# A two-layer transformer kernel with experts: gates, one norm, dense-part steps and the operand order of a down product changed

**Profile.** The page is one execution under the profiler, slowest core; times in us unless marked ns, Lnnn a source line. Parts: engine busy times, 40 slices in busy tenths (PEclk is TensorE's granted clock), DMA queues, the critical chain, the costliest instruction groups (busy, mean ns, idle before and its releaser), DMA issues. The chain is left out here.

```text
span 675.6 us, 13236 instructions
## 1 busy us (share of the span) xinstructions
PE 608.6 (90%) x4814; PEld 497.2 (74%) x4814; DVE 484.6 (72%) x948; ACT 350.1 (52%) x613; POOL 302.4 (45%) x366
## 2 busy tenths in 40 slices
PE   6759998899999989999699889798997999999994
PEld 5546776678888768778466667587785988989983
DVE  5976877785665676585686786647994888888882
ACT  3344564445545445634558664345663556656661
POOL 4821310144443455353426341010556677777744
PEclk9878999989999999999999999898997999999998
DMA  8437000000000000000700001097476676776740
GB/s 291 130 114 314 2 3 3 1 1 1 1 1 0 1 1 0 1 1 2 281 18 2 2 4 49 1 371 259 151 273 208 216 214 180 190 212 179 192 117 7
DMA packets 23373, 67.51 MB, mean 100 GB/s; under 512 B 5179, under 2 KB 10075, under 8 KB 22797
## 3 DMA queue, kind: packets, MB, share of 16 engines
q0 software_dynamic: 9952, 31.01, 15.8%
q1 hardware_dynamic: 13357, 35.65, 15.0%
HBM read 50.70 MB, written 16.66 MB: 100 GB/s over the span
## 5 line engine op out<-in xcount | busy, mean ns | idle before, releaser
L1270 PE MATMUL psum<-hT_split,wgu_split 128*128 128x512 f32 x408 | 103.6, 404 | 1.6 <-issue 1.3
L1270 PEld LDWEIGHTS psum<-hT_split,wgu_split 128*128 128x128 f32 x408 | 76.4, 192 | 18.6 <-issue 2.4
L2129 POOL TENSOR_TENSOR wgu_split<-expert_weights,wgu_split 128x512 fp32r<-128x512 f32 (+1 forms) x34 | 44.0, 1294 | 85.5 <-ACT wgu_split L1519 85.5
L1483 ACT ACTIVATE arena<-psum 128x768 f32<-128x768 f32 x64 | 51.5, 809 | 50.3 <-PE psum L1216 49.9
L1372 PE MATMUL psum<-down_wide_high,hidden_split 128*128 128x320 f32 x322 | 75.7, 320 | 0.2 <-DVE hidden_split L1995 0.2
L1401 ACT ACTIVATE arena<-psum 96x1024 bf16<-96x1024 bf16 (+4 forms) x80 | 61.3, 814 | 24.0 <-PE psum L1157 15.0
L1750 DVE TENSOR_REDUCE arena<-psum 128x2 f32<-128x512 f32 (+1 forms) x96 | 61.0, 683 | 16.1 <-PE psum L1185 16.0
L1287 PE MATMUL psum<-wd_split,hidden_split 128*128 128x256 f32 (+1 forms) x408 | 59.1, 295 | 1.5 <-DVE hidden_split L1869 1.5
L1235 PE MATMUL psum<-arena 128*32 128x256 f32 (+1 forms) x1024 | 50.0, 337 | 7.6 <-ACT arena L1483 5.7
L1287 PEld LDWEIGHTS psum<-wd_split,hidden_split 128*128 128x128 f32 (+1 forms) x408 | 52.9, 191 | 2.9 <-issue 1.5
L1372 PEld LDWEIGHTS psum<-down_wide_high,hidden_split 128*128 128x128 f32 x322 | 52.8, 189 | 0.5 <-issue 0.5
(11 more groups left out here) (217 smaller groups left out, 1499.4 us busy)
## 6 DMA issues: line engine op xcount, KB each, us to landing
expert_weights<-in_wgu SPq DMA_DIRECT2D x1, 4224.0 KB, 14.0
lora_rows_dram<-lora_rows_out SPq DMA_DIRECT2D x8, 512.0 KB, 5.4
lora_b<-in_wb SPq DMA_DIRECT2D x8, 448.0 KB, 4.7
gate_rows_dram<-base_rows_out SPq DMA_DIRECT2D x8, 448.0 KB, 5.0
up_rows_dram<-base_rows_out SPq DMA_DIRECT2D x7, 448.0 KB, 2.9
expert_weights<-in_wmod SPq DMA_DIRECT2D x6, 512.0 KB, 6.6
expert_weights<-in_wd SPq DMA_DIRECT2D x1, 2176.0 KB, 18.8
expert_weights<-in_wbase SPq DMA_DIRECT2D x1, 1792.0 KB, 9.0
```

Source lines behind the costliest of these rows:

```text
L1270: last = mm(pb, wgs[:, n % 2, w, c, int(kind == "u"), :], hTs[:, d, c, :], start=t == 0, stop=t == len(terms) - 1)
L1483: nc.scalar.activation(pr[n % 4], src, ACT.Exp, scale=SCALE).then_inc(done[kind], 1)
L2129: gp.tensor_tensor(wgs[:, n % 2, 1, :, :, 0:nr], wgu0[:, :, :, i * P:i * P + nr], wgs[:, n % 2, 0, :, :, 0:nr].bitcast(F32), ALU.subtract)\
```

**Starting point.**

| | us |
|---|---|
| median of 3 runs | 677.64 (677.41 to 680.07) |
| profiled execution | 677.39, span 675.6 |
| PE / DVE / ACT / POOL busy | 608.6 / 484.6 / 350.1 / 302.4 |

**Computes.**

```python
for layer in (0, 1):
    mod = (silu(c) @ wmod).reshape(4, 6, 1, 256)
    sa, ca, ga, sb, cb, gb = (mod[:, i] for i in range(6))
    ga, gb = (sign(g) * maximum(abs(g), 0.25) for g in (ga, gb))
    x = x + ga * attention(layernorm(x) * (1 + ca) + sa)   # 16 heads of 16, causal; layer 0 has 4 KV heads
    x = x + gb * ffn(layernorm(x) * (1 + cb) + sb)

def ffn0(x):   # 8 experts of 176, top 2 by softmax, and a shared one of 704 with a sigmoid gate
    out = sum_e combine[:, e] * ((silu(x @ gate_e.T) * (x @ up_e.T)) @ down_e.T)
    return out + sigmoid(x @ shared_gate.T) * shared(x)

def ffn1(x):   # dense base of 896, and per expert LoRA of rank 64 on gate, up and down; top 2 of 8
    for e in range(8):
        g = x @ base_gate + x @ gate_A[e] @ gate_B[e] * 0.25
        u = x @ base_up + x @ up_A[e] @ up_B[e] * 0.25
        h = silu(g) * u
        out += we * (h @ base_down + h @ down_A[e] @ down_B[e] * 0.25)
```

**Patch.** Four things change. (1) Layer 0's modulation for the gates (`mt 0 1`) is worked out behind the first maxima of batch 1, and the maxima's DMA goes before the gates' ones. (2) Batch 2's norm stands ahead of batch 1's first maxima and its transposes right behind the first `T`. (3) In feed-forward 0's down product the weights become the stationary operand (2 x 3 matmuls of 512 token columns, where there were 4 x 3 of 256 feature columns), so that the sum stands transposed in PSUM; ScalarE copies it to `sumT` (`dy`), PE transposes it back (`dt`), and the residual reads that. The second half's `dt` and residuals go behind layer 1's first `T`. (4) In the dense part of feed-forward 1, `sD` moves behind `sl`, `sb` behind the second block's inputs, the stores of LoRA rows move ahead of those of up rows, the loads of expert numbers on PE move into the last base products, and the first doubling of gathered rows ahead of the wait for the base rows.

```diff
@@ -78,7 +78,7 @@
 
 ORDER = [
     [
-        'mx 1 7; mx 1 8; norm 2; xT 2; norm 3; mx 1 9',
+        'xT 2; mx 1 7; mx 1 8; norm 3; mx 1 9',
         '',
         'mx 1 10',
         '',
@@ -336,6 +336,14 @@
             b, u = g // units, g % units
             if b < B:
                 job("T", L, b, u, banks=[u % 2 * 2, u % 2 * 2 + 1])
+                if L == 1 and g == 0:
+                    for b2 in (2, 3):
+                        job("dt", 0, b2, banks=[4 - b2 % 2])
+                    for b2 in (2, 3):
+                        job("res", b2, banks=[])
+                    job("rezero", banks=[])
+                    for b2 in (2, 3):
+                        job("rs", b2, banks=[])
                 beside(L, b, u, True)
             if g and u % 2 == 0:
                 b2, q2 = (g - 2) // units, (g - 2) % units // 2
@@ -375,8 +383,8 @@
         tile(2, [("rt", L, 3)], [("sB", 2)], [("oh",), ("sA", 0)])
         tile(3, [("rk",)], [("sB", 3), ("sA", 1)], [("r2",), ("hs1", 3)])
         tile(4, [("r3",), ("sA", 2)], [("sB", 4), ("sA", 3)], [("r4",), ("sA", 4)])
-        tile(5, [("r5",), ("sA", 5)], [("sB", 5), ("sA", 6)], [("sD",)])
-        tile(6, [("sl",)], [("sB", 6), ("sb",)])
+        tile(5, [("r5",), ("sA", 5)], [("sB", 5), ("sA", 6)], [])
+        tile(6, [("sl",), ("sD",)], [("sB", 6)])
         tile(7, [("sB", 7)], [])
         job("bu", 6, banks=pair())
         job("bu", 7, banks=pair())
@@ -426,6 +434,7 @@
         gate_product(0)
         up_product(0)
         inputs(1)
+        job("sb", banks=[])
         job("warm", 1, banks=[4])
         gate_sum(0)
         up_sum(0)
@@ -491,14 +500,14 @@
         stack(0, 0, j)
         for kind in ("rope", "copies"):
             job(kind, 0, 1, j, banks=[])
-    job("mt", 0, 1)
     for i in range(3):
         maxima(0, 0, 4 * i, 4 * i + 4)
         job("mod", 1, i)
     values(0, 1)
     listed(0, "stq 1 0 0; stq 1 0 1; stk 1 0 0; stq 1 1 0; stq 1 1 1; stk 1 1 0")
     job("mT", 0, 0)
-    listed(0, "mx 1 0; mx 1 4; mx 1 5; mx 1 6")
+    listed(0, "norm 2; mx 1 0; mx 1 4; mx 1 5; mx 1 6")
+    job("mt", 0, 1, banks=[5])
     for half in range(2):
         job("mt", 1, half, banks=[6 + half])
     for L in range(2):
@@ -519,6 +528,8 @@
                         job("w0", n + 2, banks=[])
                     job("wb", h, i)
                     if n == HC0:
+                        for b in (0, 1):
+                            job("dt", 0, b, banks=[3 + b])
                         for b in (0, 1):
                             job("res", b, banks=[])
                     if n == 0:
@@ -546,11 +557,7 @@
                     job("wT", L, 2)
                     job("wT", L, 3)
                 job("dn0", h, HC0 - 1, banks=[3, 4])
-            for b in (2, 3):
-                job("res", b, banks=[])
-            job("rezero", banks=[])
-            for b in (2, 3):
-                job("rs", b, banks=[])
+                job("dy", h, banks=[])
         else:
             dense_tiles()
             expert_blocks()
@@ -772,6 +779,7 @@
         qkr, at = carve(arena, at, (2, 2 * NH, HD))
         rot, at = carve(arena, at, (2 * NH, HD))
         rot2, at = carve(arena, at, (2, 2 * NH, HD))
+        sumT, _ = carve(arena, at, (DC, 2 * S))
         aT, at = carve(arena, at, (2, DC, S))
         rs, at = carve(arena, at, (S,))
 
@@ -1052,9 +1060,9 @@
                     sp.dma_start(qT[stacked(L, b)][NPART * HD + part:NPART * HD + part + 1, :, :],
                                  mT[NH * part:NH * (part + 1), slot(L, b), :]).then_inc(max_rows_landed, 16)
 
+            move_maxima(0, 0)
             save_gates(0)
             spread_gates(0)
-            move_maxima(0, 0)
             save_gates(1)
             after_pe(sp, "mt", (1, 1))
             load("wgu0", wgu0)
@@ -1064,7 +1072,7 @@
             move_maxima(1, 0)
 
             after_pe(sp, "dn0", (1, HC0 - 1))
-            after(sp, "dn0", (1,))
+            after(sp, "dt", (0, B - 1))
             after(sp, "op", (0, B - 1))
             spread_gates(1)
             load("wbase1", wbase1)
@@ -1083,15 +1091,13 @@
                     store_lora(sp, 0)
                 sp.dma_start(acc[b * S:(b + 1) * S, :].rearrange("(j p) d -> p j d", p=P),
                              x[:, b * TB:(b + 1) * TB, :]).then_inc(x_stored, 16)
-            for t in range(NT - 2):
-                if t:
-                    store_lora(sp, t)
+            for t in range(NT):
                 store_base(sp, "bg", t)
-                store_base(sp, "bu", t)
-                load_lora_b(t + 2)
-            for t in (NT - 2, NT - 1):
-                store_lora(sp, t)
-                store_base(sp, "bg", t)
+                if t + 1 < NT:
+                    store_lora(sp, t + 1)
+                if t < NT - 2:
+                    store_base(sp, "bu", t)
+                    load_lora_b(t + 2)
             for t in (NT - 2, NT - 1):
                 store_base(sp, "bu", t)
             sp.wait_ge(x_stored, 16 * B)
@@ -1114,6 +1120,7 @@
             def load_expert(i):
                 expert[i % 4] = nc.tensor.value_load(block_e[0:1, i:i + 1], min_val=0, max_val=E - 1)
 
+            first_experts = [("bg", (7,)), ("bu", (6,)), ("bu", (7,))]
             for n, (kind, key, banks) in enumerate(jobs):
                 if not banks:
                     continue
@@ -1121,6 +1128,9 @@
 
                     after(pe, k, kk)
                 pb = pt[:, banks[0], :]
+                if kind in ("bg", "xd", "bu") and (kind, key) in first_experts:
+                    pe.wait_ge(expert_ready, 1)
+                    load_expert(first_experts.index((kind, key)))
                 if kind == "mod":
                     L, i = key
                     pe.wait_ge(silu_ready, L + 1)
@@ -1282,13 +1292,21 @@
                     pe.wait_ge(d0lo_ready, n + 1)
                     pe.wait_ge(h0lo_ready, n + 1)
 
-                    for t in range(2 * TB):
+                    for c in range(DC):
                         for a, (w, d) in enumerate(PARTS):
-                            last = mm(pt[:, banks[t // TB], t % TB * D:(t % TB + 1) * D],
-                                      h0s[0:rows0(i), n % 2, d, t * P:(t + 1) * P], wd0s[0:rows0(i), n % 2, w, :],
-                                      start=i == 0 and t % TB == 0 and a == 0,
-                                      stop=i == HC0 - 1 and t % TB == TB - 1 and a == len(PARTS) - 1,
+                            last = mm(pt[:, banks[c], :], wd0s[0:rows0(i), n % 2, w, c * P:(c + 1) * P],
+                                      h0s[0:rows0(i), n % 2, d, :],
+                                      start=i == 0 and a == 0,
+                                      stop=i == HC0 - 1 and a == len(PARTS) - 1,
                                       skip_group_check=True)
+                elif kind == "dt":
+                    _, b = key
+                    after(pe, "dn0", (b // 2,))
+                    for j in range(TB):
+                        for c in range(DC):
+                            last = nc.tensor.transpose(pb[:, j * D + c * P:j * D + (c + 1) * P],
+                                                       sumT[:, c, (b % 2 * TB + j) * P:(b % 2 * TB + j + 1) * P],
+                                                       small["identf"][:, :])
                 elif kind == "xd":
                     t, = key
                     b, j = t // TB, t % TB
@@ -1326,10 +1344,6 @@
                                   start=n == 0, stop=n == 2 * NT - 1)
                 elif kind == "xt":
                     i, = key
-                    if i == 0:
-                        pe.wait_ge(expert_ready, 1)
-                        for e in range(3):
-                            load_expert(e)
                     pe.wait_ge(xtw_ready, i + 1)
                     for g in range(2):
                         last = nc.tensor.transpose(pb[:, g * P:(g + 1) * P], xtw[:, i % 2, g, :], small["identf"][:, :])
@@ -1576,6 +1590,10 @@
                     nc.scalar.activation(xst[:, :, :, :].rearrange("p e g r -> p g e r"),
                                          pt[:, banks[0]:banks[0] + 2, :].rearrange("p g (e r) -> p g e r", e=E),
                                          ACT.Copy, scale=LORA).then_inc(done[kind], 1)
+                elif kind == "dy":
+                    h, = key
+                    after_pe(act, "dn0", (h, HC0 - 1))
+                    nc.scalar.activation(sumT[:, :, :], pt[:, 3:5, :], ACT.Copy).then_inc(done["dn0"], 1)
                 elif kind == "bg":
                     t = key[0]
                     after_pe(act, kind, key)
@@ -1662,7 +1680,7 @@
                                         gate[half][:, b, :].unsqueeze(1).broadcast_to((P, TB, D)), ALU.mult)
                 if last:
                     ins.then_inc(done[kind], 1)
-                    dve.wait_ge(done[kind], nth[kind, (b // 2,) if kind == "dn0" else (L, b)] + 1)
```

(9 more changed lines are left out.)

**Effect.** The kernel now needs 0.55% more time.

| | kernel before | changed kernel |
|---|---|---|
| median us (20 runs each) | 678.38 (676.08 to 682.13) | 682.26 (679.05 to 685.61) |
| profiled execution | 677.39, span 675.6 | 682.84, span 681.0 |
| ratio | | 1.0055, 95% interval 1.0039 to 1.007 |

What follows compares the result with a forecast made beforehand. PE was taken as the limit nearly everywhere in the first feed-forward, chains through other engines at attention 0's start and the expert handover. Feed-forward -4.5, start -4, dense part +1 sum to -7.5 us: 670.1 us, range 664 to 675.5.

Steps and rivals of the forecast that it cites:

- Start, forecast -4 us: Start of attention 0: PE's 3.78 us idle for batch 2's norm goes, small costs come back, net -4 us.
- with the norm taken sooner that wait goes, and attention behind it is PE's: Start: batch 2's norm sooner removes PE's 3.78 us idle, after which PE alone limits attention 0.
- Down product, forecast -8.5 us of matmuls and -4.5 net: First feed-forward: six 512-column matmuls save 0.25 us in each of 34 steps, -8.5 us; net -4.5 after costs.
- The mis-sized term: First feed-forward: the old down product's 12 matmuls of 256 columns take 1.63 us, the six replacing them 1.37.
- The price: Feed-forward costs: 16 transposes +1.7 us, ScalarE's copy about +1.5, longer waits in the second half about +1.
- The copy of the sums: ScalarE's copy ahead of layer 1's transposes, about +1.5 us, an estimate.
- Dense part, forecast +1 us: Dense part: about -1.5 us at the first gather, +2.5 us from the later down LoRA split, net +1 us.
- the late split of the down LoRA weights: Before the first gate sum: 3.34 us of VectorE work, partly hidden by warm matmuls, taken as +2.5 us.
- The strongest way to the slower side: Handover waits take the feed-forward's gain, the norm's wait moves to the maxima, late split costs 3.34 us: about 681; slower 0.05.

**Why the prediction was wrong.**

**The main cause of the measured outcome is a transfer that met two large loads.** The prediction was 670.1 us, with a chance of 0.78 of being faster by over 0.5%; the kernel took 682.26, 0.55% slower than before. Taking away PE's 3.78 us wait for batch 2's norm brought attention 0 forward by 5.3 us, and with it the small DMAs that carry batch 1's row maxima into its queries: they were issued from 58.8 us on instead of 64.2. The change also issues the 6.4 MB of weight loads for feed-forward 0 about 3 us later (50.1 us instead of 46.75, the second), behind the gates' own DMAs. So the maxima's three DMAs, 1.9 us each in the median over the run, now took 9.0 us in the median, behind loads that land at 69.9 us. PE waited 6.08 us for them, and the matmuls behind ran at half speed for a while (2.79 us for 32 that took 1.51, 1.89 for four that took 1.34). Moving these DMAs ahead of the loads, with all else as in the change, gave 675.51 us, 0.6% faster than before; with the start's edits alone the same move took the ratio from 1.002 to 0.9923. The collision costs 6.6 to 7.8 us, about twice the loss that was measured.

The Trainium skill, DMA: Bandwidth & Descriptors, section Queues, rings and completion order, has it that on each DMA engine descriptors of one ring are taken in the order of the ring. The trace agrees in effect: issued behind the loads from 58.83 us on, the three DMAs took 9.0 us in the median to land; issued ahead of the loads, from 58.40 us on, they took 1.9. Whether it is this order, or the share of the DMA engines that the loads take, no run here tells apart.

**Start, forecast -4 us; as changed +1.6 us, without the collision -5.3 us.** The step that failed was "with the norm taken sooner that wait goes, and attention behind it is PE's". It was read from PE's waits alone. The wait did go, and its size was right; the gain is larger than the wait, which fits the granted clock, 0.53 from 50 to 56 us before and 1.00 there after. But no step asked which transfers a PE that is 5 us ahead would need earlier, and what the queue would be doing then. The rows that tell it were in the trace of before: loads issued at 46.35 and 46.75 us take 14.0 and 18.8 us to land, the second at 65.6, and batch 1's maxima DMAs were issued from 64.16 to 65.95, took 1.8 to 2.2 us each, and so were in by 68.2; PE came for them at 69.69, without a wait. A PE that comes 5.3 us sooner, at 64.5, is there before the second load has landed. In the changed kernel PE went on 0.7 us behind that landing (70.60 against 69.9). By an estimate from these rows, 65.6 + 0.7 - 64.5, the wait would have been about 2 us had the loads still landed at 65.6; the other 4 us would then be due to the change's later loads, which landed 4.3 us later. No run has the one without the other.

**Down product, forecast -8.5 us of matmuls and -4.5 net (the terms as given add to -4.3); measured +2 us alone (ratio 1.0029), and about +0.55% on top of the other parts with the maxima ahead of the loads.** The mis-sized term is the time of the old product. It was read as 1.63 us, from the row's start at 153.55 to the next gate product at 155.18. But that row starts 0.04 us after the routing product's (153.51), which itself takes about 0.22 us (157.93 to the next work at 158.15): the row's start includes a matmul that is still running. Without it the 12 matmuls took about 1.41 us and the six that replace them 1.57 - 0.22 = 1.35, so the gain is 0.06 to 0.09 us a step, not 0.25: 34 steps give 2 to 3 us. A matmul of 512 columns went out every 227 ns (2.72 us for 12), one of 256 every 118, 4 to 5 ns more than half; halving the number of weight loads had little to give.

The price was put at 4.2 us, for 16 transposes, ScalarE's copy of the sums and longer waits. In the traces it takes this gain back, which is less than that. The first half shortened by 1.2 us (first down product to the next half's first gate product: 70.7 us before, 69.5 after). The way from the second half's end to attention 1's first `pv` grew by 1.6 us (20.9 to 22.5), where the timeline of ScalarE shows what grew. The copy of the sums was in the forecast, at 1.5 us; that it uncovers the table load was not. After:

```profile
326.28 1.02 ACT L1596 ACTIVATE arena<-psum 128x1024 f32<-128x1024 f32 x1 [2.65 <-PE psum L1297]
...
327.32 1.28 ACT L1497 ACT_TABLE_LOAD   x1
...
328.61 0.81 ACT L1497 ACTIVATE arena<-psum 128x768 f32<-128x768 f32 x1
```

Before:

```profile
318.85 1.28 ACT L1483 ACT_TABLE_LOAD   x1
...
322.18 0.81 ACT L1483 ACTIVATE arena<-psum 128x768 f32<-128x768 f32 x1 [2.05 <-PE psum L1216]
```

The exponential's table load used to run while ScalarE waited for PE; the copy of the sums now stands in front of it, so copy and load, 2.3 us, both come after the last down product, and the exponential starts 2.4 us behind the attention's first matmul (326.17) where it was 0.8 us (321.41). The Trainium skill, ScalarE: Activation LUTs, section What ACT_TABLE_LOAD costs, gives a load as about 1283 ns; the trace has 1.28 us. It adds a drain of about 1380 ns for a switch to another set; here none is seen, as the exponential starts 0.01 us behind the load.

Where the measured 2 us come from is open. In the profile of the changed kernel with the maxima ahead of the loads, which kept full clock in the feed-forward, the way from the first down product to attention 1's first `pv` took 193.2 us, the same as before: gain and price cancel. In other profiles the clock fell there. In the changed kernel's, two groups of 12 matmuls in the second half (at 221.79 and 242.18) took 4.46 and 4.43 us where they took 2.88 and 2.86, +3.2 us. The drop right behind the first half showed in two of three profiles with the new product and in one of five with the old: the kernel with only the start changed has it at 222.45, and its way from the first down product to that `pv` is 196.0 us, much as with the new product and such a drop (195.6 and 196.4). So the drop is not the new product's alone, and that the new product makes it more frequent is not shown.

**Dense part, forecast +1 us; measured -2.8 us alone (ratio 0.9954).** The prediction had the late split of the down LoRA weights right in kind: the first gate sum starts 6.1 us after the first LoRA matmul in the changed kernel (517.76 to 523.89) instead of 4.6, 1.6 us later, and 7.4 us after it in the kernel with the dense part alone, 2.9 us later, where 2.5 were forecast. What it left out was PE's idle of 3.44 us ahead of the first gathered rows. In the kernel before it ended on no engine but on "issue", with three loads of expert numbers in the same place in the program; in the kernel with only the start changed, which has them there too, the same idle (3.43 us) ended on GpSimd's doubling of the gathered rows. With the LoRA rows stored sooner, their first doubling sooner and the three loads moved into the last base products, the idle was 0.8 us in the kernel with the dense part alone and 1.28 in the changed one. Which of these edits gives how much was not taken apart. PE's first 8 LoRA matmuls took 1.87 us in the changed kernel, 2.94 with the dense part alone and 3.35 before, so part of the difference is the clock, which these profiles granted differently there.

**The sum.** The three parts alone come to +1.6, +2.3 and -2.8 us by medians, +1.1 in all, and the whole measured +3.9. The intervals of the three are each about 1.5 to 1.9 us wide on either side, some 3 us together, so the gap of 2.8 us is just within them; by the ratios, 1.0003 against 1.0055, it is a little beyond. Whether the parts also hinder each other stays open. The strongest way to the slower side that the prediction named (681 us) had nearly the right time by luck: it counted on the down product's gain being taken at the handovers, which came true in part (there was little gain to take), on the norm moving its wait to the maxima's VectorE work, which did not, as the wait went to the maxima's DMA, and on the late split costing its full 3.34 us, while the dense part as a whole gained 2.8.

**What to carry to other kernels.**

When an engine's wait is taken away, list what the engine needs next and by which queue it comes: a small transfer that was issued as a large load was about to land now meets it, and the gain turns into a wait. Large loads that are not needed soon belong behind the small ones on the path; here the place of one batch's small DMAs was worth 1%. And read the time of a group of matmuls from step to step or between two rows that don't overlap: a row's start can lie under the matmul before it, which made a gain of 0.06 to 0.09 us a step look like 0.25.

**What the runs showed of the hardware.**

Three DMAs of 8 KB, 1.9 us to land in the median over the run, took 9.0 us in the median and 10.3 at most behind 6.4 MB of loads of the same issuer; from the first issue (58.83) to the work that they release (70.60) it was 11.8 us. With the 6.08 us of PE idle, the granted clock was 0.68 in the stretch from 60 to 76 us, where it was 1.00 before; this idle stretch cost its own length and some 2 us more. The clock also fell behind the first half of the feed-forward in three of eight profiles, in kernels with either down product, so one profile of each kernel does not show which change brings such a drop. And a copy put on ScalarE exposed a table load of 1.28 us that had been hidden in an idle time.
